# A block of a fused transformer, its two stages in one program: earlier loads in the second maxima, and sums of exponentials over key chunks added by VectorE

### Which function is being tuned?

```python
x = x + tanh(g_xattn[0]) * attention0(layernorm(x), ctx)       # softmax(q k / sqrt(32)) v
x = x + tanh(g_ffn[0]) * ternary_ffn(layernorm(x))             # weights rounded to -1, 0, 1; inner width 2048
x = x + tanh(g_xattn[1]) * attention1(layernorm(x), ctx, ctx)
x = x + tanh(g_ffn[1]) * mixture(layernorm(x))
# attention1
qk = q @ k.T; scores = qk / sqrt(32)
probs = softmax(scores)
feats = stack([scores.mean, scores.max(-1).mean, probs.var(-1).mean])   # one row per head
t = exp(clip(mlp(feats)))                                               # a temperature per head
out = softmax(qk / (2 * t)) @ v @ Wo.T
# mixture: 8 experts, each takes the 24 rows with the highest affinity
affinity = softmax(x @ gate_w.T).T
gating, idx = top_k(affinity, 24)
h = silu(x[idx] @ w_gate.T) * (x[idx] @ w_up.T)                         # inner width 2048
out = zeros.at[idx].add(gating * (h @ w_down.T))
```

### What does the change do?

Both stages become functions that return their five programs, and one block runs trunk and mixture of each engine one behind the other, with no barrier and no clearing of semaphores in between; both use one tensor of eight PSUM banks.

SyncE waits for the last unit but one of the key and value units before it loads three blocks into slots that lie over the transposed context, and a fourth over the query weights; GpSimd copies the context's last columns aside for the last values unit. The next three blocks are each requested after the one before has landed. The two places used once now hold blocks 1 and 2, no longer 0 and 1, and the mixture's first request waits for one product, no longer three.

In the second attention VectorE adds the three key chunks of a round, and TensorE multiplies ones with the result (4 products in place of 12); the last round is done as before. The warming products at the mixture's start are 10, no longer 6.

```diff
-OWN, AFTER_FIRST, AFTER_VALUES, AFTER_FFN = range(0, 7), range(7, 10), range(10, 15), range(15, 20)
+OWN, AFTER_FIRST, BEFORE_LAST_VALUES, AFTER_VALUES, AFTER_FFN = range(0, 7), range(7, 10), range(10, 13), range(13, 15), range(15, 20)
...
-MOE_SLOTS = [6, 0, 1, *AFTER_FIRST, 4, 3, *AFTER_FFN, *AFTER_VALUES, 5, 20, 21, 22, 23, 2]
-NSLOT, TRUNK_SLOTS, ONCE = len(MOE_SLOTS), 19, 2
+MOE_SLOTS = [6, 0, 1, *AFTER_FIRST, 4, 3, *AFTER_FFN, *BEFORE_LAST_VALUES, 5, *AFTER_VALUES, 20, 21, 22, 23, 2]
+NSLOT, TRUNK_SLOTS, ONCE = len(MOE_SLOTS), 19, (1, 2)
...
     def exponentials(self, act, n):
         act.wait_ge(self.turned_mm, n + 1)
-        if n >= 2:
+        if n >= 2 and self.sums:
+            act.wait_ge(self.values_mm, n - 1)
+            act.wait_ge(self.sums_ready, n - 1)
+        elif n >= 2:
             act.wait_ge(self.pv_mm, n - 1)
...
+    def add_chunks(self, dve, link, n):
+        nc, S = self.nc, self.S
+        dve.wait_ge(self.exp_done, n + 1)
+        if n >= 2:
+            dve.wait_ge(self.pv_mm, n - 1)
+        total = self.sums[n % 2]
+        link(nc.vector.tensor_tensor(total, S.ET[:, n % 2, :, 0, :], S.ET[:, n % 2, :, 1, :], ALU.add))
+        rows = SIZES[CHUNKS * (n % ROUNDS) + 2]
+        nc.vector.tensor_tensor(total[0:rows], total[0:rows], S.ET[0:rows, n % 2, :, 2, :], ALU.add).then_inc(self.sums_ready, 1)
+
+    def weigh_sums(self, pe, n):
+        nc, S = self.nc, self.S
+        c, half = n // ROUNDS, n % ROUNDS
+        pe.wait_ge(self.sums_ready, n + 1)
+        for g in range(HPC):
+            last = nc.tensor.matmul(self.value_banks[c % len(self.value_banks)][g * DH:(g + 1) * DH, NQ:2 * NQ], S.ones[:, 0:DH], self.sums[n % 2][:, g, :],
+                                    start=False, stop=(half == ROUNDS - 1), skip_group_check=True)
+        last.then_inc(self.pv_mm, 1)
... (trunk, SyncE)
+                sp.wait_ge(kv_mm, NUNITS - 1)
+                sp.wait_ge(tail_copied, 1)
+                expert_pieces(13, 16, own_slots=False)
+                expert_pieces(16, 17)
                 sp.wait_ge(kv_mm, NUNITS)
-                expert_pieces(13, 18, own_slots=False)
-                expert_pieces(18, TRUNK_SLOTS)
+                expert_pieces(17, TRUNK_SLOTS, own_slots=False, one_by_one=True)
                 sp.wait_ge(T1.parts_ready, 2)
-                expert_pieces(19, 20, own_slots=False)
+                expert_pieces(19, 20, own_slots=False, one_by_one=True)
                 sp.wait_ge(T1.turned_mm, DC * ROUNDS)
-                S.load_expert_piece(sp, 0)
+                S.load_expert_piece(sp, ONCE[0])
                 expert_pieces(20, 21, own_slots=False)
                 sp.wait_ge(T1.pv_mm, DC * ROUNDS)
-                S.load_expert_piece(sp, 1)
+                S.load_expert_piece(sp, ONCE[1])
... (trunk, TensorE; weigh_values is the half of weigh with V, weigh_ones the half with ones)
                     if n >= 1:
-                        T1.weigh(pe, n - 1)
+                        T1.weigh_values(pe, n - 1)
+                    if n >= 2:
+                        T1.weigh_sums(pe, n - 2)
+                    if n == DC * ROUNDS:
+                        T1.weigh_ones(pe, n - 1)
... (trunk, VectorE)
-                for c in range(DC):
-                    T1.divide(dve, link, c)
+                for n in range(DC * ROUNDS - 1):
+                    T1.add_chunks(dve, link, n)
+                    if n >= ROUNDS and n % ROUNDS == 0:
+                        T1.divide(dve, link, n // ROUNDS - 1)
+                T1.divide(dve, link, DC - 1)
... (mixture, SyncE and TensorE)
-                for n in range(NSLOT + ONCE, NPIECES - 1):
-                    sp.wait_ge(w_used, n - NSLOT + 1)
+                for n in range(NSLOT + len(ONCE), NPIECES - 1):
+                    sp.wait_ge(w_used, 1 if n == NSLOT + len(ONCE) else n - NSLOT + 1)
...
-                keep_busy(nc, S, ob, 6)
+                keep_busy(nc, S, rb, 10)
... (whole kernel)
-        trunk_stage(nc, S, A)
-        mixture_stage(nc, S, A, out)
+        trunk, mixture = trunk_stage(nc, S, A), mixture_stage(nc, S, A, out)
+        with nc.Block() as block:
+            @block.sync
+            def _(sp):
+                trunk.sync(sp)
+                mixture.sync(sp)
... (and so for the other four engines)
```

More of the change, by code:

```diff
@@ L1 @@
+from collections import namedtuple
 from contextlib import ExitStack
@@ L129 @@
     pass
+Programs = namedtuple("Programs", "sync gpsimd tensor scalar vector")
 def keep_busy(nc, S, bank, count):
@@ new lines, in trunk_stage @@
+    m = S.m.part("trunk")
+    sem = m.sem
+    mlp, DM = A["mlp"], S.DM
+    big = S.big
+    KT0, VT0, KT1, VT1, ctxT, W, tern = S.KT0, S.VT0, S.KT1, S.VT1, S.ctxT, S.W, S.tern
+    quarter_in = [sem(f"quarter_in{n}") for n in range(2 * DC)]
+    x_in, cols_in, gates_in, bias_v_in, bias_o_in, mlp_in = (sem(n) for n in ("x_in", "cols_in", "gates_in", "bias_v_in", "bias_o_in", "mlp_in"))
+    tail_copied = sem("tail_copied")
+    pool_own, ident_done, consts_done, gates_done, dve_own = (sem(n) for n in ("pool_own", "ident_done", "consts_done", "gates_done", "dve_own"))
@@ new lines, in trunk_stage, with squared, head_banks @@
+    SETS = NE_BUF = 4
+    mb, tops1 = big[:, 5, :], big[:, 6, :]
+    SQUARES_ACT = [h for h in range(NH) if h % 3 == 2]
+    def squared(n):
+        on_act = sum(h <= n for h in SQUARES_ACT)
+        return (square_act, on_act) if n in SQUARES_ACT else (square_dve, n + 1 - on_act)
+    def head_banks(h):
+        return big[:, 2 * (h % SETS):2 * (h % SETS) + 2, :]
+    W_BEFORE = [0, DC, DC + 2, DC + 4]
+    halves = slice(0, PIECE // 2), slice(PIECE // 2, PIECE)
+    quarters = [slice(i * D, (i + 1) * D) for i in range(DC)]
@@ new lines, in gpsimd @@
+    def gpsimd(pool):
+        nc.gpsimd.memset(S.ident[:], 0.0).then_inc(pool_own, 1)
+        pool.wait_ge(pool_own, 1)
+        nc.gpsimd.affine_select(out=S.ident[:], in_=S.ident[:], compare_op=ALU.not_equal, fill=1.0,
+                                base=0, pattern=[[-1, P]], channel_multiplier=1).then_inc(ident_done, 1)
+        nc.gpsimd.memset(S.ones[:], 1.0).then_inc(ident_done, 1)
+        nc.gpsimd.memset(S.tops[:], 0.0).then_inc(consts_done, 1)
+        nc.gpsimd.memset(S.ones_r[:].bitcast(F32), 1.0).then_inc(consts_done, 1)
+        nc.gpsimd.memset(S.neg_round[:], -ROUND).then_inc(consts_done, 1)
+        nc.gpsimd.memset(S.w2T[:, DM:P], 0.0).then_inc(consts_done, 1)
+        nc.gpsimd.memset(S.lower[:], -1.0).then_inc(pool_own, 1)
+        nc.gpsimd.memset(S.group[:], 1.0).then_inc(pool_own, 1)
+        pool.wait_ge(pool_own, 3)
+        nc.gpsimd.affine_select(out=S.group[:], in_=S.group[:], compare_op=ALU.is_ge, fill=0.0, base=0,
+                                pattern=[[-DH, HPC]], channel_multiplier=1).then_inc(pool_own, 1)
+        for g in range(HPC):
+            pool.wait_ge(pool_own, 4 + g)
+            nc.gpsimd.memset(S.lower[g * DH:g * DH + 1, :], 0.0).then_inc(pool_own, 1)
+        pool.wait_ge(pool_own, 8)
+        nc.gpsimd.affine_select(out=S.group[:], in_=S.group[:], compare_op=ALU.is_ge, fill=0.0, base=DH - 1,
+                                pattern=[[DH, HPC]], channel_multiplier=-1).then_inc(consts_done, 1)
+        pool.wait_ge(ctx_rest, DC)
+        nc.gpsimd.tensor_copy(S.ctx_tail[:], ctxT[:, :, :, (KC - 1) * P:NK]).then_inc(tail_copied, 1)
+        Q.add_output_bias(pool, 0)
+        Q.add_output_bias(pool, 1)
@@ new lines, in scalar, with table_of, high, w_high_halves @@
+    def scalar(act):
+        def table_of(function, column=0):
+            nc.scalar.activation(S.table[:, column:column + 1], S.ones[:, 0:1], function)
+        def high(dst, src, done):
+            nc.scalar.copy(dst, src).then_inc(done, 1)
+        def w_high_halves(n):
+            act.wait_ge(*arrived("w", n))
+            if n >= 2:
+                act.wait_ge(kv_mm, V0 if n == 2 else K1)
+            for half in halves:
+                high(W[n % 2][:, 0, half], piece("w", n)[:, half], w_high)
+        def keys_out(u):
+            _, layer, g = UNITS[u]
+            o, cols = g // 2, UNIT_COLS[g % 2]
+            act.wait_ge(kv_mm, u + 1)
+            if layer:
+                if u in SUM_UNITS:
+                    n = SUM_UNITS[u]
+                    nc.scalar.activation(S.w_step[:, n:n + 1], unit_bank(u)[:, SUM_AT:SUM_AT + 1], ACT.Copy, scale=MEAN).then_inc(sum_out, 1)
+                nc.scalar.activation(KT1[:, o, cols], unit_bank(u)[:, 0:cols.stop - cols.start], ACT.Identity,
+                                     bias=S.cols[:, 1, 1, o:o + 1], accum_out=S.ksum[:, o, g % 2:g % 2 + 1]).then_inc(k_act, 1)
+            else:
+                nc.scalar.activation(KT0[:, o, cols], unit_bank(u)[:, 0:cols.stop - cols.start], ACT.Identity, bias=S.cols[:, 0, 1, o:o + 1]).then_inc(k_act, 1)
+        def values_out(u):
+            _, layer, j = UNITS[u]
+            act.wait_ge(kv_mm, u + 1)
```

(114 more changed lines are left out.)

1823 lines of the change are left out of this document (844 added, 979 removed).

### What does the profiler show before the change?

How to read it: one execution, slowest core, us unless ns; L and a number is a source line. 1 busy time by engine, 2 the same in 40 slices (tenths; PEclk the granted TensorE clock), 3 DMA queues, 4 the chain that set the end, 5 groups by cost and what they waited for, 6 DMA issues and landing times.

```text
span 443.4 us, 7662 instructions; the slowest of 8 cores (436.4 to 443.4 us)
## 1 busy us (share of the span) xinstructions
PE 336.9 (76%) x3254; PEld 183.1 (41%) x3254; DVE 179.5 (40%) x325; ACT 135.3 (31%) x219; POOL 7.8 (2%) x30
## 2 busy tenths in 40 slices
PE   3999989989987988969999658466456666547563
PEld 3996668866655566636433112111012111111121
DVE  2627898577849941233645211121112211121221
ACT  3565656795747843342111000000000000000000
POOL 2000000010010000010000000000000000000000
PEclk9989999999997588886999965856766865885689
DMA  7997553666999269489599999999999999999992
GB/s 187 342 340 252 172 187 123 205 211 239 322 327 346 96 200 309 163 250 319 170 302 336 340 347 344 345 333 356 316 333 348 341 344 336 341 343 334 340 343 67
DMA packets 20475, 124.69 MB, mean 281 GB/s; under 512 B 3110, under 2 KB 4470, under 8 KB 5850
## 3 DMA queue, kind: packets, MB, share of 16 engines
q1 hardware_dynamic: 20442, 124.20, 83.4%
HBM read 123.99 MB, written 0.20 MB: 280 GB/s over the span
## 4 chain that ended last, share of the span: by engine, by line
DMA 45%; PE 9%; DVE 0%; issue 0%; SPq 0%; ACT 0%
DMA ring<-in_moe_gate 23%; DMA ring<-in_moe_down 15%; DMA ring<-in_moe_up 7%; PE moe_gu L1203 4%; PE moe_ob L135 2%; PE moe_yb L1203 1%; PE moe_fb L1226 1%; SPq L1133 0%; PE moe_gu L1187 0%; PE moe_yb L1172 0%; PE moe_fb L1289 0%; PE moe_rb L1166 0%; DVE once L1380 0%; PE moe_gu L1257 0%; ACT scatter L1301 0%
## 5 line engine op out<-in xcount | busy, mean ns | idle before, releaser
L1203 PE MATMUL moe_gu<-ring,xe 128*32 128x512 f32 x496 | 87.0, 781 | 44.7 <-DMA ring<-in_moe_gate 33.7
L1380 DVE STREAM_TRANSPOSE once<-moe_gu 128x512 f32<-128x512 f32 x32 | 22.9, 716 | 121.6 <-PE moe_gu L1203 121.4
L1317 ACT ACTIVATE sg<-moe_fb 128x96 f32<-128x96 f32 x32 | 8.0, 250 | 180.4 <-PE moe_fb L1226 180.4
L1203 PEld LDWEIGHTS moe_gu<-ring,xe 128*32 128x32 f32 x496 | 13.8, 123 | 81.5 <-issue 67.5
L1386 DVE STREAM_TRANSPOSE once<-moe_gu 128x512 f32<-128x512 f32 x32 | 22.9, 717 | 44.8 <-PE moe_gu L1203 44.7
L516 PE MATMUL trunk_big<-w,ctxT 128*128 128x512 f32 (+1 forms) x144 | 39.7, 424 | 0.1
L1203 PE MATMUL moe_yb<-ring,xs 128*32 128x512 f32 x128 | 19.5, 684 | 15.5 <-DMA ring<-in_moe_down 14.5
L516 PEld LDWEIGHTS trunk_big<-w,ctxT 128*128 128x128 f32 (+1 forms) x144 | 26.5, 191 | 11.1 <-issue 4.5
L1226 PEld LDWEIGHTS moe_fb<-once,both 128*32 128x32 f32 x512 | 18.5, 138 | 27.7 <-issue 26.3
L260 ACT ACTIVATE work<-trunk_big 128x1200 f32<-128x1200 f32 x16 | 18.7, 1171 | 26.2 <-PE trunk_big L252 26.2
L1203 PE MATMUL moe_rb<-ring,xs 128*32 128x512 f32 x96 | 17.5, 808 | 11.2 <-DMA ring<-in_moe_down 9.2
(11 more groups left out here) (212 smaller groups left out, 431.7 us busy)
## 6 DMA issues: line engine op xcount, KB each, us to landing
ring<-in_moe_gate SPq DMA_DIRECT2D x31, 1024.0 KB, 32.6
ring<-in_moe_up SPq DMA_DIRECT2D x31, 1024.0 KB, 32.8
ring<-in_moe_down SPq DMA_DIRECT2D x31, 1024.0 KB, 32.6
ring<-in_ffn SPq DMA_DIRECT2D x12, 1024.0 KB, 7.7
ring<-in_kv SPq DMA_DIRECT2D x3, 1024.0 KB, 11.0
ring<-in_wq SPq DMA_DIRECT2D x2, 1024.0 KB, 9.3
ring<-in_wo SPq DMA_DIRECT2D x2, 1024.0 KB, 12.4
ring<-in_ctx SPq DMA_DIRECT2D x4, 361.0 KB, 8.5
```

The source lines that it names most:

```text
L1203: last = nc.tensor.matmul(bank[t * ST:(t + 1) * ST, :], operand(t), w[:, t * BANK:(t + 1) * BANK], start=start, stop=stop)
L1380: nc.vector.transpose(parts[:, 2 * (p % 2), :], gu[:, 2 * p % 3, :]).then_inc(gate_out, 1)
```

### How long did it take before?

| what | value |
|---|---|
| time, median of 3 runs | 446.04 us |
| profiled execution: its own time | 445.38 us |
| its span, the slowest of 8 cores | 443.4 us (the cores 436.4 to 443.4) |
| busy: TensorE, VectorE, ScalarE | 76%, 40%, 31% of the span |
| moved by DMA | 124.69 MB, 281 GB/s over the span |
| last values unit ends, last block of the first group is requested | 157.15 us, 157.18 us |
| rounds of the second attention: first product, end of the last projection | 162.90 us, 193.28 us |
| mixture: first statistics on VectorE, first product with an expert block | 195.82 us, 210.63 us |

### What did the forecast say?

The prediction took transfers to bound the kernel from 216 us to the end, with compute through the second attention setting their start. Terms 3.5 + 1.7 + 1.9 + 0.2 - 0.5 = 6.8 us turned 446.0 into 439.2 us, range 435.0 to 443.5.

### Faster or slower?

New time over old: 0.9746, so faster.

434.55 us (median of 4 runs, 433.85 to 435.46) beside 445.68 us for the kernel before (4 runs): a ratio of 0.9746, with a 95% interval of 0.9711 to 0.9781. The profiled execution took 434.76 us, its span is 433.1 us (the cores 424.1 to 433.1).

A forecast was written before the change was run, and what follows sets the result against it.

The forecast's parts named there:

- The end is set by the start of the experts' products: From 216 us on, transfers bind the kernel; the end was claimed to move with the start of the mixture's products.
- The four blocks loaded in the first pause bring nearly nothing: First of three early DMA standstills, share 0.00: four blocks loaded there only fill the places sooner, bringing nearly nothing by themselves.
- The rounds gain 3.5 us: Second attention's eight rounds: 2.4 us from slow rounds, 0.6 us from projections, 0.5 us from a stall, 3.5 us in all.
- a quarter of the 1.94 us stall: Path of compute through the second attention: a quarter of a 1.94 us stall was counted as gained, 0.5 us.
- The 2.4 us for sums at the lower clock: Second attention: three slow rounds, sums of ones taking 1.23 us each, some 0.8 us of which goes, bring 2.4 us.
- VectorE's additions don't hold the exponentials: Second attention: VectorE's two additions of 400 elements cost under 0.78 us each, and it has been idle 7 us between divisions.
- the 451.5 us forecast for the other case: Second attention: additions hold the exponentials 1.1 us a round, 8.8 us in place of the 3.5 gain; chance of slower 0.04.
- The barrier gives 1.7 us: Between trunk and mixture: the barrier held VectorE for 1.69 us, which goes; counted as 1.7 us gained.
- The further 0.2 us for one barrier less at the end: End of the kernel: one barrier less was claimed to give 0.2 us.
- The longer warming costs 0.5 us: Mixture's start: four more warming products may stand in the way of the transposes, costing 0.5 us.
- The first request after one product gives 1.9 us: Mixture's start: filling the first freed slot after the first product, not the third, brings the transfers forward by 1.9 us.

### Why the forecast had the direction and missed the size

The main cause of the gain: the rounds of the second attention lost the stalls in which TensorE waited for its own instructions to arrive. The rounds take 25.5 us in place of 30.9 us (mean of eight cores), and TensorE's idle time without a releaser in them fell from 3.2 to 0.1 us. Two parts of the change do this together: the blocks of expert weights that used to be requested all at once for the time of the rounds are now requested earlier and then one behind the other, and additions on VectorE take eight of the twelve products with ones out of a round. Put back together they cost 6.5 us (440.67 us beside 434.15 us on the same chip), the rounds being 30.7 us again. Alone, with the other kept, each costs little: putting the twelve products back made the rounds 0.8 us longer, putting the loads back 2.3 us. With the loads of before, the additions are worth 2.8 us of rounds; with the new ones, at most 0.8 us. The remaining 4.4 us of the gain (445.02 to 440.67 us) stand with what is left of the change. With the stages in two blocks again, and the rest kept, the kernel took 435.9 us; on the same chip the changed kernel with only its first request moved back, which leaves the mean span as it is, took 433.91 us. So the joined program is worth some 2 us of the 4.4; the rest was not taken apart.

That the stalls are waits for instructions is read from the traces: all 64 stalls of at least 0.25 us in the rounds of the ten profiled executions end 1.16 to 1.60 us after a packet of 16,384 bytes on the instruction queue has landed. That the loads delay these packets shows with the products held the same: without the additions, and with the blocks requested at once, the first such packet of the rounds starts 9.5 us after their first product (mean of eight cores); with the blocks requested as in the changed kernel it starts after 7.0 us. In the kernel before it starts after 9.5 us, and with nothing but its loads one behind the other after 7.1 us. On the one core where it still came after 9.5 us there was a stall of 2.94 us, although the engines had a share of only 0.34 in that stretch. And fewer products need fewer packets: four in the rounds of most cores without the additions, three with them. The Trainium skill, page "Runtime: NRT & Kernel Launch", section "Instruction fetch mechanics", says that an engine's instructions are fetched in blocks of 16 KiB through a DMA queue of its own while the block before is executed, and that this is mostly hidden. The size agrees with the packets here; that it is hidden does not hold in these rounds, where the kernel before lost 3.2 of 30.9 us to it.

The clock is not the main part. In the rounds of the kernel before the granted clock was 0.50 for 6.7 us in the mean of eight cores, in two profiles of the changed kernel for 4.1 and 5.4 us; there it fell near the start of the rounds, on cores without any such stall.

Point by point:

- The end is set by the start of the experts' products, since from there on the DMA engines are full and the blocks left are the same. This held. From the first product with an expert block to the end the kernel before needed 231.1 us, the changed one 231.3 us (means of eight cores), and the start came 10.2 us sooner. The waiting of the DMA engines says the same: their idle time from 145 us to the end fell from 34.1 to 25.2 us. The pause when all places were full, around the first product, shrank from 4.4 to 0.9 us.
- The four blocks loaded in the first pause bring nearly nothing. This failed. Beside the same kernel with these four loads late, filling the first pause took 8.3 us of idle time from the DMA engines, and 5.6 us of it came back later, most of it in the rounds. (In the kernel before, 157.18 us is the request of the first of the seven blocks behind the last values unit, not of the last, which comes at 163.51 us.) Requested late, with all else kept, the four blocks run beside the rounds; the kernel took 436.93 us, a ratio of 0.985 in place of 0.9747, and the last of the first 26 blocks landed 7.2 us after the first product, no longer 3.8 us. And the loads one behind the other need them: the kernel before with such loads alone had rounds of 27.8 us and gained 0.2%, inside its interval of no difference, as SyncE's last requests came late and the mixture started 4.7 us after the last projection in place of 2.6.
- The rounds gain 3.5 us, of which a quarter of the 1.94 us stall, 0.5 us. This is the step that failed. They gained 5.4 us. The stall was read on one core and taken for something that mostly stays; over eight cores it was 3.2 us and went almost wholly. The 2.4 us for sums at the lower clock, on the other hand, were too many. They counted three slow rounds where the core they were read from has two, with sums of 1.23 us at 167.5 and 178.3 us. And with the loads one behind the other, taking the products out brought at most 0.8 us in all, as TensorE then waits for the exponentials instead: 2.0 us in the rounds with the twelve products, 3.7 us with four.
- VectorE's additions don't hold the exponentials. This held: an addition of 400 elements takes 0.58 us, in the rounds of the changed kernel's slowest core every wait of ScalarE ended with TensorE's scores and none with VectorE, and the 451.5 us forecast for the other case did not come.
- The barrier gives 1.7 us. This held: from the last projection to the first statistics it is 0.88 us in place of 2.6. The further 0.2 us for one barrier less at the end don't show: the stretch from the first product to the end is 0.2 us longer.
- The longer warming costs 0.5 us. It cost nothing that shows; the choice of rows went from 13.0 to 12.1 us. At the full clock it takes 11.8 us in both kernels, and before the change three cores had 14.2 to 14.8 us, with products at the lower clock in it. How much of this is the missing barrier and how much the warming was not tried separately.
- The first request after one product gives 1.9 us. This failed too: with the wait for three products put back the kernel took 433.91 us with the same mean span (429.9 and 429.8 us). The request behind it waits for the fourth product in both and comes 4.6 us after the first product began, and blocks requested earlier are still landing until 3.8 us after it.

The direction came from the terms that held; that two misses of 1.9 us cancel is luck. The forecast sum of 6.8 us held one term too small by 1.9 us (the rounds), one that isn't there (1.9 us), and 1.4 us too little for the start of the mixture. From the traces, the rounds (5.4), the gap (1.7) and the choice (0.9) make 8.0 us of the 10.0 us between the mean spans; up to 1.9 us more were the clock of 0.81 in the profiled execution of the kernel before, from about 17 to 33 us. The medians differ by 11.1 us there, and by 10.9 us on another chip, where two profiles had that clock on half the cores. On a third chip, where none of the four profiles taken had it, the changed kernel with its first request moved back took 433.91 us beside 443.8 us, 9.9 us less. So a part of the 11.1 us is probably this clock, which argues for a gain of about 10 us by the change itself; about 2 us of that stand in no stage and stay open.

### What carries over to other kernels?

Read a stall without a releaser on all cores before it is called a fixed cost, and look for an instruction packet that lands just before it ends. If the DMA engines are full of transfers that nobody needs yet, spread these or move them into an idle stretch, and count them as a cost to the engine that runs the most instructions, not as free prefetch. Parts of a change that meet in one wait are not additive: here one was worth 2.8 or 0.8 us depending on the other, so each has to be tried with and without the other. Moving the first of a row of requests forward brings nothing if the second stays.

### What did the runs show of the hardware that was not expected?

TensorE can stand still for up to 3.5 us inside a run of products that wait for no other engine, because its instructions have not arrived. On all eight cores of the kernel before the first such stall is in the same kind of product, and in ten profiled executions all 64 stalls of at least 0.25 us ended 1.16 to 1.60 us after an instruction packet of 16,384 bytes had landed. With the 1 MB blocks requested at once the first packet of the rounds started 9.5 us after their start, with one block at a time, and the same products, after 7.1 us. Behind most of the longer stalls the granted clock was 0.50 (1.2 GHz) for 3.4 to 6.8 us.

In some executions the granted clock is 0.81 for 14 to 18 us of dense products early in the kernel: on all eight cores in the first profile of the kernel before, on cores 4 to 7 alone in two profiles taken on one other chip (in one of them for another 5 to 6 us from about 54 us), and on no core in the other seven. Up to the first scores it cost 1.5 us (cores 4 to 7 beside cores 0 to 3 of one execution) to 1.9 us (between executions). The Trainium skill, page "TensorE: Matmul & The Clock Gate", Part 1, states a third clock of 13/16 that holds for a whole die; 0.81 is that number, and that cores 0 to 3 kept 1.00 while cores of the other die had 0.81 agrees with it.
